# Causal self-attention: queries and keys in two fp32r parts instead of three bf16 parts, query chunks outermost

**Profiler page.** One profiled execution on the slowest core, in us unless ns is written; L12 is line 12 of the kernel. 1 busy time (PEld: TensorE's weight loads), 2 busy tenths in 40 slices (PEclk: granted clock), 3 DMA queues, 4 the chain that ended last, 5 costly groups with the idle time before them and its releaser, 6 DMA issues. The chain is left out here.

```text
span 1267.5 us, 20579 instructions
## 1 busy us (share of the span) xinstructions
PE 1106.9 (87%) x7001; PEld 603.3 (48%) x7001; DVE 805.2 (64%) x1600; ACT 666.1 (53%) x748; POOL 240.4 (19%) x176
## 2 busy tenths in 40 slices
PE   5858999999969999997289999897558999999997
PEld 4713333333323333325279999787443344343433
DVE  7679988877857787805855666456892443444443
ACT  3504456665645566684423333222216887878784
POOL 0090000000000000004340000031902444434443
PEclk9959999999979999999689999978757999999998
DMA  4674201500430000003110000000545555545562
GB/s 129 178 98 64 38 2 28 75 1 2 64 41 1 2 2 2 1 1 123 56 43 1 0 0 0 2 9 20 136 116 122 119 119 114 121 116 130 114 136 50
DMA packets 36036, 75.27 MB, mean 59 GB/s; under 512 B 7950, under 2 KB 24462, under 8 KB 31758
## 3 DMA queue, kind: packets, MB, share of 16 engines
q1 hardware_dynamic: 35520, 74.03, 26.7%
q0 software_dynamic: 432, 0.10, 0.1%
HBM read 58.28 MB, written 9.44 MB: 53 GB/s over the span
## 5 line engine op out<-in xcount | busy, mean ns | idle before, releaser
L653 DVE TENSOR_REDUCE att_pmax<-att_banks 128x1 f32<-128x512 f32 (+3 forms) x640 | 352.2, 604 | 69.4 <-PE att_banks L531 40.5
L633 ACT ACTIVATE att_prob<-att_banks 128x1024 f32<-128x1024 f32 (+3 forms) x320 | 276.0, 895 | 225.8 <-PE att_banks L574 121.3
L1601 ACT ACTIVATE ffn_hid<-ffn_banks 128x1536 f32<-128x1536 f32 x171 | 239.6, 1449 | 55.4 <-PE ffn_banks L1554 55.4
L531 PE MATMUL att_banks<-att_kst,att_qst 96*128 (+4 forms) x640 | 214.6, 364 | 46.1 <-DMA att_kst<-scratch_qk_parts 18.9
L1615 DVE SCALAR_TENSOR_TENSOR keep_v<-ffn_banks,keep_b,keep_attn 128x512 f32<-128x512 f32 x128 | 96.1, 751 | 177.6 <-PE ffn_banks L1562 177.6
L570 PE MATMUL att_banks<-att_qst,att_kst 99*128 (+4 forms) x640 | 178.7, 352 | 2.0 <-DMA att_qst<-att_nrow 0.7
L1545 POOL TENSOR_TENSOR keep_v<-keep_v 128x512 f32<-128x512 f32 x96 | 123.3, 1284 | 214.3 <-DVE keep_v L1615 214.2
L531 PEld LDWEIGHTS att_banks<-att_kst,att_qst 96*128 96x128 bf16 (+1 forms) x640 | 61.0, 98 | 204.6 <-issue 102.2
L1554 PE MATMUL ffn_banks<-keep_stack,keep_w 98*128 98x512 f32 x512 | 154.9, 425 | 3.5 <-PEq L106 3.3
L585 PE MATMUL att_banks<-att_prob,att_vg 128*32 128x512 f32 (+3 forms) x1280 | 148.4, 540 | 4.9 <-ACT att_osb L642 4.9
L1554 PEld LDWEIGHTS ffn_banks<-keep_stack,keep_w 98*128 98x128 f32 x512 | 87.9, 192 | 113.0 <-ACT ffn_hid L1601 60.1
(11 more groups left out here) (229 smaller groups left out, 1604.8 us busy)
## 6 DMA issues: line engine op xcount, KB each, us to landing
keep_attn<-scratch_gates SPq DMA_DIRECT2D x128, 256.0 KB, 4.5
scratch_qk_parts<-qkv_parts SPq DMA_DIRECT2D x32, 192.0 KB, 3.1
att_kst<-scratch_qk_parts SPq DMA_DIRECT2D x18, 256.0 KB, 15.2
keep_stack<-route_th SPq DMA_DIRECT2D x32, 128.0 KB, 2.3
att_qst<-scratch_qk_parts SPq DMA_DIRECT2D x3, 768.0 KB, 9.5
qkv_x<-in_x SPq DMA_DIRECT2D x4, 512.0 KB, 6.6
keep_x<-in_x SPq DMA_DIRECT2D x4, 512.0 KB, 6.8
keep_stack<-route_tl SPq DMA_DIRECT2D x16, 128.0 KB, 2.4
```

Of the source, the lines that this page charges most:

```text
L531: last = pe.matmul(out, qst[0:KROWS, at(query(r, h, qb * P), P)], kst[0:KROWS, at(query(r, h, c * CH), width)], start=True, stop=not diagonal)
L633: act.activation(prob[:, s % 3, heads, off:CH], banks[:, 2 * pair:2 * pair + 2, off:CH], ACT.Exp, scale=SCALE).then_inc(exp_done, 1)
L653: return dve.tensor_reduce(pmax[:, n, c:c + 1], banks[:, bank, 0:width], AX.X, ALU.max)
L1601: act.activation(hid[:, first:first + len(own), :], banks[:, A + UB * (j % 2):A + UB * (j % 2) + len(own), :], ACT.Gelu).then_inc(gelu_don ...
```

**Old kernel.**

- median of three runs: 1272.34 us (1271.03 to 1275.82)
- the profiled execution: 1269.32 us, span 1267.5 us
- TensorE (PE) busy: 1106.9 us, 87% of the span
- VectorE (DVE) busy: 805.2 us, 64%
- ScalarE (ACT) busy: 666.1 us, 53%
- GpSimd (POOL) busy: 240.4 us, 19%
- mean granted TensorE clock: 0.933
- DMA: 75.27 MB, mean 59 GB/s

**Computes.**

```python
x = x + attn(layernorm(x), w_qkv, w_out, b_out)      # the change acts here
x = x + cross_attn(layernorm(x), ctx_1024, ...)
x = x + moe_ffn(layernorm(x), ...)

def attn(x, w_qkv, w_out, b_out):        # x: 1 x 2048 x 256, 16 heads of 16
    q, k, v = split(einsum('btc,fc->btf', x, w_qkv), 3)
    att = einsum('bhqd,bhkd->bhqk', q, k) * 16 ** -0.5
    att = where(causal, att, -inf)
    out = einsum('bhqk,bhkd->bhqd', softmax(att), v)
    return einsum('btc,oc->bto', out, w_out) + b_out
```

**Patch.** Queries and keys are written as two fp32r parts (a high part and the remainder, stored as float32), in two row halves. Heads 0 and 2 of a group lie in rows 0 to 49, heads 1 and 3 in rows 64 to 113: 48 rows of parts (three products) and two rows for the maxima. The mask matmuls are gone. For the maxima the mask is added by VectorE in one tensor_tensor_reduce on the 256 diagonal tiles; for the exponents GpSimd zeroes the masked part afterwards. The value tensor holds its column of ones from the start. Query chunks are outermost and head groups inside them, without loops. One order of items for all engines is made by a small model in Python that prefers a maxima matmul where several could start at one time. Loads go chunk by chunk.

```diff
-Q_PART = [0, 1, 2, 0, 1, 0]
-K_PART = [0, 0, 0, 1, 1, 2]
-KROWS = HD * len(Q_PART)
-MROWS = KROWS + 3
+HR = 2
+HALF = P // HR
+KROWS = 3 * HD
+MROWS = KROWS + 2
...
             for n in range(NQ):
                 ft, c = n % FT, n // FT
-                sp.wait_ge(p3_ready, n + 1)
+                sp.wait_ge(lo_ready, n + 1)
                 for half in range(2):
                     g = 2 * (ft % KD) + half
-                    sp.dma_start(io["qk_parts"][ft // KD, g, c].rearrange("a p t -> p a t"),
-                                 parts[half * GF:(half + 1) * GF, n % SLOTS, :, :]).then_inc(stored[n % SLOTS], 16)
+                    for r in range(HR):
+                        first = half * GF + r * HF
+                        sp.dma_start(io["qk_parts"][ft // KD, g, c, r].rearrange("a p t -> p a t"),
+                                     parts[first:first + HF, n % SLOTS, :, :].bitcast(F32)).then_inc(stored[n % SLOTS], 16)
...
+def chunk_order():
+
+    return [(g, qc) for qc in range(NC) for g in range(NG)]
+class Plan:
...
+            choices = []
+            if score < 2 * len(self.steps):
+                k, pair = score // 2, score % 2
+                ci = self.steps[k][0]
+                if ci in rows_ready and k <= value + self.SLOTS - 1:
+                    choices.append((max(pe, pair_free[pair], rows_ready[ci]), 1, "score"))
+            if head:
+                ready = max(pe, bank_free[ring_n % self.RING])
+                if head[0] == "out":
+                    ready = max(ready, copied[head[1]])
+                choices.append((ready, 0, "ring"))
+            if value < len(self.steps) and (value, 1) in exp_end:
+                ci, kb, off = self.steps[value]
+                before = copied.get(ci - 1, 0.0) if kb == 0 else 0.0
+                if not (kb == 0 and ci >= 1 and ci - 1 not in copied):
+                    choices.append((max(pe, exp_end[value, 1], before), 2, "value"))
...
+            start, _, kind = min(choices)
...
+                if head[0] == "rows":
+                    rows_ready[head[1]] = dve + 2700
...
+            def load(g, c):
+                cols = slice(query(g, 0, c * CH), query(g, 0, c * CH) + 2 * CH)
+                for r in range(HR):
+                    q, k = io["qk_parts"][0, g, c, r], io["qk_parts"][1, g, c, r]
+                    for dst, row, src, n in ((qst, 0, q, 2), (kst, 0, k, 1), (qst, 2 * HD, q, 1), (kst, HD, k, 2)):
+                        rows = slice(r * HALF + row, r * HALF + row + n * HD)
+                        sp.dma_start(dst[rows, cols].bitcast(F32),
+                                     src[0:n].rearrange("a (d h) t -> (a d) (h t)", h=HG // HR)).then_inc(part_in[g][c], 16)
+
+            load(0, 0)
+            sp.dma_start(future[:, :], io["future"]).then_inc(future_in, 16)
+            for g in range(1, NG):
+                load(g, 0)
+            sp.wait_ge(ones_set, 1)
+            for r in range(HR):
+                sp.dma_start(kst[r * HALF + KROWS:r * HALF + MROWS, :].bitcast(F32).rearrange("a (n t) -> a n t", t=CH),
+                             ones[:, :].bitcast(F32)).then_inc(ones_in, 16)
             sp.dma_start(wout[:, :, :], io["woutT"].rearrange("(k p) f -> p k f", p=P)).then_inc(wout_in, 16)
             for g in range(NG):
+                load(g, 1)
+            for ci, (g, qc) in enumerate(chunks):
+                sp.wait_ge(ring_read, ring["rows", ci] + 1)
+                own = query(g, 0, qc * CH)
+                for r in range(HR):
+                    sp.dma_start(qst[r * HALF + KROWS:r * HALF + MROWS, own:own + 2 * CH].bitcast(F32)
+                                 .rearrange("a (n t) -> a n t", t=P),
+                                 nrow[r * NU:(r + 1) * NU, ci % 2, :].bitcast(F32)).then_inc(nm_in[ci % 2], 16)
+                if qc + 2 < NC:
+                    load(g, qc + 2)
...
+                for pair in range(2):
+                    pool.wait_ge(exp_done, 2 * k + pair + 1)
+                    own = prob[:, k % 3, 2 * pair:2 * pair + 2, off:off + P]
+                    pool.affine_select(out=own, in_=own, pattern=[[0, 2], [1, P]], compare_op=ALU.is_ge, fill=0.0,
+                                       base=0, channel_multiplier=-1).then_inc(masked, 1)
...
-                if diagonal:
-                    last = pe.matmul(out[:, width - P:width], identb[:, :], mask_qk[:, :], start=False, stop=True)
...
-                    if diagonal:
-                        last = pe.matmul(out[:, 0:P], identb[:, :], mask_kq[:, :], start=False, stop=True)
...
+                if u not in junk_of:
+                    return dve.tensor_reduce(out, banks[:, bank, 0:width], AX.X, ALU.max)
+                n = junk_of[u]
+                if n >= 2:
+                    dve.wait_ge(ring_read, ring["max", diagonal_tiles[n - 2]] + 1)
+                return dve.tensor_tensor_reduce(junk[:, n % 2, 0:width], banks[:, bank, 0:width], future[:, CH - width:CH], 1.0,
+                                                NEGBIG, ALU.add, ALU.max, out)
```

More of the change, by code:

```diff
@@ L340, in causal_steps @@
     return [(qc, kb, max(kb - BPC * qc, 0) * P) for qc in range(NC) for kb in range(BPC * (qc + 1))]
[L343 to L395, removed]
@@ new lines, in chunk_order, with __init__, weave, ring_cost @@
+def chunk_order():
+    return [(g, qc) for qc in range(NC) for g in range(NG)]
+class Plan:
+    RING = 3
+    SLOTS = 3
+    AFTER = 4
+    def __init__(self):
+        self.chunks = chunk_order()
+        self.tiles, self.steps, self.last_tile, self.first_step, self.last_step = [], [], {}, {}, {}
+        for ci, (g, qc) in enumerate(self.chunks):
+            for qb in range(qc * BPC, (qc + 1) * BPC):
+                for c in range(qc + 1):
+                    for h in range(HG):
+                        self.tiles.append((ci, qb, c, min(CH, (qb + 1) * P - c * CH), h))
+            self.last_tile[len(self.tiles) - 1] = ci
+            self.first_step[ci] = len(self.steps)
+            self.steps += [(ci, kb, off) for q, kb, off in causal_steps() if q == qc]
+            self.last_step[ci] = len(self.steps) - 1
+        self.order = []
+        self.weave()
+        self.ring = {item: n for n, item in enumerate(i for i in self.order if i[0] in ("max", "rows", "out"))}
+    def weave(self):
+        pe = dve = act = 0.0
+        bank_free, pair_free, slot_free = [0.0] * self.RING, [0.0] * 2, [0.0] * self.SLOTS
+        rows_ready, exp_end, value_end, copied = {}, {}, {}, {}
+        maxima = [("max", u) for u in range(len(self.tiles))]
+        score, value, ring_n = 0, 0, 0
+        due, outs, ocopies, splits = [], [], [], []
+        def ring_cost(item):
+            return 75 + 1.03 * self.tiles[item[1]][3] if item[0] == "max" else 250 if item[0] == "rows" else 800
+        def copy_out():
+            ci = ocopies.pop(0)
+            self.order.append(("ocopy", ci))
+            end = max(act, value_end[self.last_step[ci]]) + 600
+            copied[ci] = end + 100
+            outs.append(("out", ci))
+            return end
+        while maxima or due or outs or ocopies or value < len(self.steps):
+            if ocopies and (act <= max(pe, value_end[self.last_step[ocopies[0]]]) or score // 2 > self.last_step[ocopies[0]] + 2):
+                act = copy_out()
+            head = None
+            if due and (due[0][0] <= 0 or not maxima):
+                head = due[0][1]
+            elif outs and (copied[outs[0][1]] <= pe or not maxima):
+                head = outs[0]
+            elif maxima:
+                head = maxima[0]
+            choices = []
[14 more added lines that the diff above has]
+                    choices.append((max(pe, exp_end[value, 1], before), 2, "value"))
+            if not choices:
+                act = copy_out()
+                continue
+            start, _, kind = min(choices)
+            pe = start
+            if kind == "score":
+                k, pair = score // 2, score % 2
+                ci, kb, off = self.steps[k]
+                self.order.append(("score", k, pair))
+                pe += 30 + (CH - off) * 0.85
+                done = value_end.get(k - self.SLOTS, 0.0)
+                act = max(act, pe + 60, done) + 200 + 1.667 * (CH - off)
+                pair_free[pair] = act + 60
+                masked = 900 if kb >= BPC * self.chunks[ci][1] else 100
+                exp_end[k, pair] = act + masked
+                score += 1
+            elif kind == "value":
+                ci, kb, off = self.steps[value]
+                self.order.append(("value", value))
+                pe += 70 + (CH - off) * 1.75
+                value_end[value] = pe + 100
+                if value == self.last_step[ci]:
+                    ocopies.append(ci)
+                value += 1
+            else:
+                if head[0] == "rows":
+                    due.pop(0)
+                    while splits:
+                        self.order.append(splits.pop(0))
```

(195 more changed lines are left out.)

271 lines of the change are left out of this document (61 added, 210 removed).

**After the run.** Change in run time: +0.56%.

Twenty runs of the changed kernel have a median of 1292.33 us (1269.44 to 1325.4); twenty of the kernel before, 1272.27 us (1269.39 to 1276.15). The ratio, changed over before, is 1.0056 (95% interval 1.003 to 1.0082).

What follows compares the result with a forecast made beforehand. VectorE was to bound self-attention: its 395 us, its stall at the start and a tail of about 30 us end attention near 545 us instead of 562. Net 16 us gained gives 1256 us, range 1226 to 1286.

Steps and rivals of the forecast that it cites:

- TensorE's clock: Self-attention after the start: TensorE's matmuls priced at full-clock times, with no term for further time at half clock.
- the gain that was forecast: Whole kernel: net 16 us gained, to 1256 us, with attention ending near 545 us instead of 562.
- TensorE's sum falls by 12 us; side by side it falls further: Self-attention matmuls: 512 masks save 28 us, fp32r gives back 16; heads side by side save some tens of us more.
- the stores end near 70 us, some 8 us after the values: Start: 64 stores instead of 32, about 0.68 us each to issue on SyncE, take 43 us and end near 70 us.
- the first maxima rows wait behind some 70 loads, first exponent near 110 us: Start of attention: first chunk's maxima row issued behind some 70 loads; first exponent near 110 us, 15 to 20 us lost.
- The loss forecast: Start of attention: 15 to 20 us lost by the late first exponent, with a few maxima done in it.
- VectorE bounds with 395 us, tail 30 us, end near 545 instead of 562: Self-attention: VectorE's reductions and small work, 395 us, plus start stall and 30 us exponent tail, end near 545 us.
- the 0.50 forecast: Maxima on VectorE: 256 masked reductions estimated at 0.5 us each.
- The way to the other side: Self-attention: masked reductions at 0.7 us and late maxima rows add 35 to 50 us to VectorE: about 1290 us; slower 0.25.

**Why the prediction was wrong.**

The forecast was 1256 us with 1226 to 1286, because mask matmuls leave TensorE and VectorE's 395 us would set the end. The measured median is 1292.3 us against 1272.3 us, outside the range and on the other side.

**The main cause, and the step that failed: TensorE's clock.** After the start the forecast priced all of TensorE's work at full clock and put further time at half clock at nothing, without a reason. In the profiled executions half clock takes 171 us between 60 and 600 us instead of 48. A straight line through the changed kernel's twenty runs, span against time at half clock, has a slope of 0.32 and a correlation of 0.99, so the 123 us more are worth 39 us, more than the whole loss of 23.4 us between the profiled spans (1290.9 against 1267.5). Without them the change would have won some 16 us; this is a reckoning, not a run. That it is also the gain that was forecast is luck, as the terms behind that gain were off (below).

What can bring the clock down was shown on the kernel before: with its maxima and score matmuls cut from 96 and 99 rows to 48 and 50, and order, columns and waits kept, it took 1578.4 us instead of 1272.3, with TensorE busy 60.00 of 60 us at a clock of 0.50. The change makes this cut, from 96 to 48 rows and from 99 to 50, to put two heads in the two halves. The number format is not behind it: a later stage of the changed kernel, with fp32r matmuls of 98 rows between ones of 128, ran at 1.00 for 280 us. The Trainium skill, page "TensorE: Matmul & The Clock Gate", section "Part 1: The HAM clock gate", says that the clock follows how busy the engine has lately been. By the busy time that a profile records, these runs disagree with it: busy all the time, and still at half clock.

On the changed kernel itself the rows are the likeliest cause, but not shown alone. With both heads of a pair in one half, so that fewer rows work at a time, its median clock fell from 0.881 to 0.855, though the ranges overlap (0.843 to 0.908, 0.818 to 0.885). With the scores then read over 114 rows instead of 50 the median stayed, at 0.854. That the changed kernel falls at some moments and not at others, and differently in each run, fits a kernel near the edge; where the edge lies was not tried.

**The step "TensorE's sum falls by 12 us; side by side it falls further".** Right that heads in the two halves can run side by side: two 512-column scores take 0.40 us together, and 0.63 us when both heads are put in one half. The Trainium skill, page "TensorE: Matmul & The Clock Gate", section "Why this matters for your kernels", says that small-K matmuls in distinct row groups run concurrently; the trace agrees, with these 0.40 us. The sizes were off. The kernel with both heads in one half took 1331.6 us, 39 us more, of which only 12 to 15 us remain when runs with the same time at half clock are set side by side (by that straight line), not some tens; a pair of the changed kernel that meets a maxima matmul still takes 0.60 us. By the forecast's own rows, 0.23 us against 0.21 over 1,090 matmuls gives back 22 us, not 16, so that 6 us are left of the 12. And a load of weights, which the forecast left out, takes 212 ns on average for the fp32r maxima against 98 ns for the bf16 ones before; whether that holds up the narrow matmuls was not tried.

**The step "the stores end near 70 us, some 8 us after the values".** Wrong. I carried 0.68 us per issue over from stores of 192 KB; the 128 KB ones have a median of 0.43 us, the last starts at 55.3 us, and the first maxima matmul starts at 66.3 us, 1.9 us earlier than before.

**The step "the first maxima rows wait behind some 70 loads, first exponent near 110 us".** Right: 112.3 us, with one wait of 31.6 us for that DMA. The loss forecast, 15 to 20 us, is near too: with each chunk's next loads issued after its rows, the first exponent came at 94.0 us and the kernel took 1264.2 us, 28 us less, 12 to 14 of them by that straight line at equal time at half clock, the rest with a higher clock that the five runs may owe to chance.

**The step "VectorE bounds with 395 us, tail 30 us, end near 545 instead of 562".** Wrong in the bound. VectorE is busy 366.1 of the 542 us from 60 to 602, less than the 395 us forecast, and TensorE 470.0 at a mean clock of 0.84. Only at full clock does VectorE come near to setting the pace (54.66 of 60 us). The masked reductions cost VectorE 113.7 us and 21.3 us for reading the results, 0.53 us each, near the 0.50 forecast. Self-attention ended at 581 us before (not 562), as the last scaled output shows, and at 602 us after. Maxima run ahead of the exponents, are done at 530 us, and leave a tail of 72 us, in which ScalarE is busy 58.58 us, instead of 44 us before.

**The way to the other side** was named as dear reductions and late rows, 1290 us. The rows were late, but the reductions were not dear, and the time at half clock that made the difference was not in it. That 1290 us came close to the measured 1292 is luck.

**What to carry to other kernels.**

Fewer rows in a matmul can cost time although its columns stay: in the kernel before, half the rows took TensorE's clock down to half for most of self-attention, with the engine busy throughout, and added 306 us. When a change cuts the contraction rows, forecast one case at full clock and one at half, and read the granted clock stretch by stretch, and the clock of every run, before looking for waits. Small transfers that gate the first work should be issued ahead of large loads that are needed later: that alone was worth 12 to 14 us here at equal time at half clock.

**What the runs showed of the hardware that was not expected.**

- The rows that matmuls use bear on the granted clock, and recorded busy time alone does not tell it: 96 and 99 rows, 56.53 of 60 us busy, clock 1.00; the same kernel with 48 and 50 rows, 60.00 of 60 us busy, clock 0.50.
- Added matmuls do not lift the clock by themselves: 640 extra full-height ones of 256 columns, one ahead of each 48-row maxima matmul, made it 0.50 for most of self-attention and cost 471 us, 0.74 us each with what the lower clock took. Their operand was constant; whether that matters was not tried.
- Going from a matmul of 48 rows to a taller one costs time: at full clock 0.42 us pass from a 48-row matmul of 512 columns to a 114-row one, against 0.23 us between two of 128 rows.
- An issue on SyncE's queue took a median of 617 ns for a store of 192 KB in 192 rows of 1 KB, and 433 ns for 128 KB in 64 rows of 2 KB; whether the bytes or the rows make the difference was not tried.
